# The cell's last gate and the output's last addition in another place, and another order of the first scores, in a one-core attention and recurrence kernel

**Profile.** How to read it: one execution, slowest core, us unless ns; L and a number is a source line. 1 busy time by engine, 2 the same in 40 slices (tenths; PEclk the granted TensorE clock), 3 DMA queues, 4 the chain that set the end, 5 groups by cost and what they waited for, 6 DMA issues and landing times.

```text
span 890.5 us, 15128 instructions
## 1 busy us (share of the span) xinstructions
PE 846.6 (95%) x5431; PEld 497.6 (56%) x5431; DVE 529.0 (59%) x687; ACT 450.4 (51%) x585; POOL 568.3 (64%) x299
## 2 busy tenths in 40 slices
PE   6989999999999999999999999999999999999997
PEld 4555566555656545655656645665556645665442
DVE  6676765566466646666466646666466646666422
ACT  5456465455545524555555525555455525555430
POOL 4637684376567647776567647776567647776465
PEclk9899999999999999999999999999999999999999
DMA  8000000000000000000000000000000000000000
GB/s 236 1 1 1 25 1 1 1 14 26 2 14 14 1 25 12 1 13 24 1 13 13 1 24 13 1 13 24 1 13 13 1 24 13 1 14 1 2 25 12
DMA packets 28491, 14.22 MB, mean 16 GB/s; under 512 B 11154, under 2 KB 26032, under 8 KB 28464
## 3 DMA queue, kind: packets, MB, share of 16 engines
q1 hardware_dynamic: 28416, 13.84, 5.4%
q10 hardware_dynamic: 48, 0.02, 0.0%
HBM read 6.83 MB, written 2.10 MB: 10 GB/s over the span
## 4 chain that ended last, share of the span: by engine, by line
PE 86%; DVE 8%; issue 2%; ACT 2%; POOL 2%; DMA 0%; DVEq 0%; POOLq 0%; ACTq 0%
PE st L863 19%; PE misc L879 13%; PE pv L879 9%; PE st L796 9%; PE mx L844 8%; PE st L871 6%; PE mx L905 6%; PE st L898 3%; DVE NM L592 3%; PE pv L796 2%; PE misc L779 2%; PE misc L796 2%; PE pv L779 1%; DVE KL L578 1%; PE mx L779 1%
## 5 line engine op out<-in xcount | busy, mean ns | idle before, releaser
L592 DVE TENSOR_REDUCE NM<-mx 128x2 f32<-128x1024 f32 x256 | 313.9, 1226 | 183.2 <-PE mx L844 183.1
L426 ACT ACTIVATE probs<-st 128x1024 f32<-128x1024 f32 x256 | 256.8, 1027 | 71.5 <-PE st L871 64.9
L309 POOL TENSOR_TENSOR PSUMK<-probs 128x1024 f32<-128x1024 f32 x64 | 153.4, 2397 | 217.8 <-ACT probs L426 217.8
L315 POOL TENSOR_TENSOR PSUMK<-PSUMK,probs 128x1024 f32<-128x1024 f32 x64 | 152.8, 2387 | 6.1
L322 POOL TENSOR_TENSOR PSUMK<-PSUMK,probs 128x1024 f32<-128x1024 f32 x64 | 152.6, 2385 | 6.1
L879 PE MATMUL misc<-probs,VALL 128*64 128x512 f32 x512 | 125.7, 600 | 12.5 <-DVE RES L638 9.5
L879 PE MATMUL pv<-probs,VALL 128*64 128x512 f32 x512 | 125.2, 608 | 0.2 <-DVE RES L563 0.2
L844 PE MATMUL mx<-KH,QH 64*128 64x512 f32 x512 | 108.0, 415 | 6.7 <-DVE NM L592 6.0
L863 PE MATMUL st<-QH,KH 64*128 64x512 f32 x512 | 105.3, 405 | 0.6 <-ACT probs L426 0.6
L863 PE MATMUL st<-QL,KH 64*128 64x512 f32 x512 | 102.0, 393 | 0.0
L863 PE MATMUL st<-QH,KL 64*128 64x512 f32 x512 | 102.0, 392 | 0.0
(11 more groups left out here) (183 smaller groups left out, 1221.0 us busy)
## 6 DMA issues: line engine op xcount, KB each, us to landing
XSH<-XH SPq DMA_DIRECT2D x8, 256.0 KB, 2.4
XSL<-XL SPq DMA_DIRECT2D x8, 256.0 KB, 2.4
RES<-in_L_attn_data_dram SPq DMA_DIRECT2D x8, 256.0 KB, 2.8
out_dram<-RES SPq DMA_DIRECT2D x8, 256.0 KB, 2.3
RX<-R SPq DMA_DIRECT2D x112, 2.0 KB, 1.7
probs<-in_L_attn_W_qkv_dram SPq DMA_DIRECT2D x3, 512.0 KB, 5.6
AT<-in_L_attn_data_dram SPq DMA_DIRECT2D x2, 512.0 KB, 7.1
MROW<-TM SPq DMA_DIRECT2D x62, 4.0 KB
```

What stands on the lines that cost most here:

```text
L309: nc.gpsimd.tensor_tensor(PSUMK[:, s % 2, :, :], e[:, :, 0, :], e[:, :, 1, :], ALU.add).then_inc(sum_part, 1)
L315: nc.gpsimd.tensor_tensor(PSUMK[:, s % 2, :, :], PSUMK[:, s % 2, :, :], probs[:, s % 2, :, 2, :], ALU.add).then_inc(sum_part, 1)
L426: nc.scalar.activation(probs[:, s % 2, :, u, :], st[:, u % 2, :, :], ACT.Exp, scale=SCALE).then_inc(exp_done, 1)
L592: nc.vector.tensor_reduce(NM[:, 0:4 * TB].rearrange("p (h a b) -> p h a b", h=2, a=2)[:, :, s % 2, b], mx[:, :, :], AX.X, ALU.max, negate= ...
```

**Starting point.**

| what | value |
|---|---|
| measured time | 889.63 us, median of three runs |
| profiled execution | 892.3 us, its span 890.5 us |
| TensorE matmuls busy | 846.6 us, 95% of the span |
| VectorE / ScalarE / GpSimd busy | 529.0 / 450.4 / 568.3 us |
| granted TensorE clock, mean | 0.994 |
| the same from 20 to 30 us | 0.66 |
| chain that ended last | TensorE 86%, VectorE 8% |

**Task.**

```python
xn = layernorm(x)
# attention
qkv = xn @ W_qkv + b_qkv                       # 128 -> 3 * 1024, 16 heads of 64
attention = softmax(q @ k.T / 8)               # per batch and head, 512 x 512
a = (attention @ v) @ W_out + b_out
# cell: 8 steps (the batches), the 512 rows side by side
ft = sigmoid(xt @ wf.T + c @ uf.T + bf)
it = sigmoid(xt @ wi.T + c @ ui.T + bi)
gt = tanh(xt @ wc.T + c @ uc.T + bc)
c = ft * c + it * gt
h = tanh(xn @ wo.T + c_final @ uo.T + bo)      # the last gate, of every batch
out = x + a + h
```

**Modification.** In every later batch, TensorE's last gate goes from the end of the stretch j = 0 to the stretch j = 1, directly ahead of the output projection; ScalarE's `tanh_h` and TensorE's wait for it move along. At j = 2 VectorE does `finish` after the low parts of the first of the two new pairs, no longer after both, the copied maxima and the divisors; the last batch keeps the old place.

In the first batch, the bias product is split in two around the fourth maxima block. Only one of the four value projections stays ahead of the first scores, and three move behind the projections of pair 3. The maxima and scores of the first pairs are in another order, and the statistics of batches 3 to 7 (`moments`) are cut into `spread` and `aggregate` and laid elsewhere between the maxima.

```diff
--- before.py
+++ after.py
@@ -99,7 +99,7 @@
         misc = ctx.enter_context(nc.psum_tensor("misc", [P, L], f32))
 
 
-        first_v = [pv[:, :], misc[:, :], pv[:, :], misc[:, :]]
+        first_v = [misc[:, :], pv[:, :], misc[:, :], pv[:, :]]
         first_q = [st[:, 0, 0, :], st[:, 1, 0, :], pv[:, :], st[:, 0, 0, :]]
         first_k = [st[:, 0, 1, :], st[:, 1, 1, :], misc[:, :], st[:, 0, 1, :]]
         q_banks, k_banks = [st[:, 0, 0, :], st[:, 1, 0, :]], [st[:, 0, 1, :], st[:, 1, 1, :]]
@@ -449,11 +449,8 @@
             for k in range(2):
                 hi_gates(k)
             deviation(1, 3)
-            for tb in range(2):
-                evac_v(tb + 1, 0, tb, first_v[tb])
             nc.scalar.activation(spare[:, 1:2], epst[:, :], ACT.Exp)
-            for tb in range(2, TB):
-                evac_v(tb + 1, 0, tb, first_v[tb])
+            evac_v(1, 0, 0, first_v[0])
             act.wait_ge(bias_half, 1)
             for i in range(3):
                 act.wait_ge(wl_done[i], 1)
@@ -487,6 +484,8 @@
                     if first and j == 0:
                         hi_q(3, 3, first_q[3])
                         hi_k(3, 3, first_k[3])
+                        for tb in range(1, TB):
+                            evac_v(tb + 1, 0, tb, first_v[tb])
                         evac_values(t, j)
                         act.wait_ge(gw_lo, 2)
                     if first:
@@ -504,7 +503,7 @@
                             hi_k(t + 4 + k, s + 4 + k, k_banks[k])
                     if first:
                         recur(s + 1)
-                    if j == 0 and not first:
+                    if j == 1 and not first:
                         tanh_h(n - 1)
                     if last and j == 3:
                         tanh_h(N - 1)
@@ -521,13 +520,19 @@
         def _(dve):
             nc.vector.memset(epst[:, :], EPS).then_inc(eps_set, 1)
 
-            def moments(n):
+            def spread(n, blocks=range(TB)):
                 dve.wait_ge(ld_x[(n - 1) // 2 if n < 5 else 2] if n else ld_x0, 16)
-                for b in range(TB):
+                for b in blocks:
                     nc.vector.bn_stats(stats[:, n, b, :], x_all[:, n, b, :]).then_inc(bn_part, 1)
+
+            def aggregate(n):
                 for b in range(TB):
                     dve.wait_ge(bn_part, TB * n + b + 1)
                     nc.vector.bn_aggr(mv[:, n, b, :], stats[:, n, b, :]).then_inc(bn_done, 1)
+
+            def moments(n):
+                spread(n)
+                aggregate(n)
 
             def invert(k, n0, n1):
 
@@ -657,25 +662,25 @@
             maxima(0, 0, 2)
             lo_q(1, 1, first_q[1])
             maxima(0, 0, 3)
+            dve.wait_ge(bias_fold, 1)
+            nc.vector.tensor_tensor(bfin[:, :], pv[:, 0:1], bcol[:, B_OUT:B_OUT + 1], ALU.add).then_inc(bias_fin, 1)
             dve.wait_ge(first_turned, 1)
             nc.vector.tensor_copy(TM[:, :], mx[0:4 * TB, 0, 0:P]).then_inc(first_tm, 1)
             lo_k(1, 1, first_k[1])
-
-            dve.wait_ge(bias_fold, 1)
-            nc.vector.tensor_tensor(bfin[:, :], pv[:, 0:1], bcol[:, B_OUT:B_OUT + 1], ALU.add).then_inc(bias_fin, 1)
             invert(1, 1, 3)
 
             maxima(1, 1, 0)
             lo_state(0, state)
             maxima(1, 1, 1)
-            moments(3)
-            moments(4)
+            spread(3, (0, 1))
             maxima(1, 1, 2)
             lo_q(2, 2, first_q[2])
             maxima(1, 1, 3)
             lo_k(2, 2, first_k[2])
             dve.wait_ge(d_first, 32)
             take_max(0)
+            spread(3, (2, 3))
+            aggregate(3)
 
             def step(n, first, last):
                 for j in range(STRETCHES):
@@ -695,13 +700,20 @@
                         forget(s)
                         lo_x(s + 1)
                         if j == 0:
-                            moments(5)
+                            moments(4)
                         admit(s)
                         update(s)
                     if first and j == 0:
                         maxima(2, 2, 2)
+                        spread(5, (0, 1))
                         maxima(2, 2, 3)
-                    if coming:
+                        spread(5, (2, 3))
+                        maxima(3, 3, 0)
+                        aggregate(5)
+                        maxima(3, 3, 1)
+                        spread(6, (0, 1))
+                        maxima(3, 3, 2)
+                    elif coming:
                         for b in range(TB - 1):
                             maxima(t + 3, s + 3, b)
                     if first:
@@ -712,14 +724,13 @@
                         for k in range(2):
                             lo_q(t + 4 + k, s + 4 + k, q_banks[k])
                             lo_k(t + 4 + k, s + 4 + k, k_banks[k])
+                            if j == 2 and not first and k == 0:
+                                finish(n - 1)
                     if first:
                         forget(s + 1)
                         if s + 2 < N:
                             lo_x(s + 2)
                         admit(s + 1)
-                    if first and j == 0:
-                        for m in range(6, N):
-                            moments(m)
                     if not first and j != 1 and coming:
                         take_max(STRETCHES * n + j + 1)
                     if not first:
@@ -727,15 +738,20 @@
                             fill_divisors(n, j, t, a)
                     if j == 1 and not first:
                         join(n - 1)
-                    if j == 2 and not first:
+                    if j == 2 and not first and not ahead:
                         finish(n - 1)
                     if first or j == 1:
                         take_max(STRETCHES * n + j + 1)
                     if first:
                         update(s + 1)
+                        if j == 0:
+                            spread(6, (2, 3))
+                            aggregate(6)
                         lo_state(s + 2)
                     if first and j < 3:
                         divisors(t, s, mx[:, 1, :], t + 1)
+                        if j == 0:
+                            moments(7)
                         divisors(t + 1, s + 1, mx[:, 0, :], t + 2)
                     elif last and j == 3:
                         divisors(t, s, mx[:, 1, :], PAIRS - 1)
@@ -941,18 +957,24 @@
             for k in range(2):
                 turn_gates(k)
             score_maxima(0, 0, 2)
+
+            def fold_bias(pairs):
+                for c in pairs:
+                    last = nc.tensor.matmul(pv[:, 0:1], WO[:, c, :], bcol[:, B_V + c:B_V + c + 1],
+                                            start=(c == 0), stop=(c == PAIRS - 1))
+                if c == PAIRS - 1:
+                    last.then_inc(bias_fold, 1)
+
+            pe.wait_ge(ld_wo, 16)
+            pe.wait_ge(gw_hi, 1)
+            pe.wait_ge(gw_raw, 1)
+            fold_bias(range(4))
+            score_maxima(0, 0, 3)
+            fold_bias(range(4, PAIRS))
             pe.wait_ge(wl_done[2], 1)
-            for tb in range(2):
-                pe.wait_ge(gw_hi, tb + 1)
-                pe.wait_ge(gw_raw, tb + 1)
-                project_v(0, tb, XH[:, 0, :], XL[:, 0, :], first_v[tb])
-            score_maxima(0, 0, 3)
-            pe.wait_ge(ld_wo, 16)
-            pe.wait_ge(v_evac, 1)
-            for c in range(PAIRS):
-                last = nc.tensor.matmul(pv[:, 0:1], WO[:, c, :], bcol[:, B_V + c:B_V + c + 1],
-                                        start=(c == 0), stop=(c == PAIRS - 1))
-            last.then_inc(bias_fold, 1)
+            pe.wait_ge(gw_hi, 2)
+            pe.wait_ge(gw_raw, 2)
+            project_v(0, 0, XH[:, 0, :], XL[:, 0, :], first_v[0])
             pe.wait_ge(pads_nm, 1)
             turn_first()
             pe.wait_ge(ones_set, 1)
@@ -983,18 +1005,16 @@
                         scores(0, 0, 0, 0, (0, 1, 2))
                         pe.wait_ge(q_lo, 2)
                         pe.wait_ge(k_lo, 2)
-                        scores(0, 0, 0, 1, (0, 1, 2))
+                        scores(0, 0, 0, 1, (0,))
+                        score_maxima(1, 1, 1)
+                        scores(0, 0, 0, 1, (1, 2))
                         pe.wait_ge(bias_fin, 1)
-                        project_v(0, 2, XH[:, 0, :], XL[:, 0, :], first_v[2])
-                        score_maxima(1, 1, 1)
-                        pe.wait_ge(v_evac, 2)
-                        project_v(0, 3, XH[:, 0, :], XL[:, 0, :], first_v[3])
+                        project(0, 2, 0, q_done, first_q[2])
                         scores(0, 0, 0, 0, (3,))
                         scores(0, 0, 0, 1, (3,))
-                        pe.wait_ge(v_evac, TB)
-                        project(0, 2, 0, q_done, first_q[2])
+                        score_maxima(1, 1, 2)
+                        pe.wait_ge(v_evac, 1)
                         project(0, 2, DIM, k_done, first_k[2])
```

(15 more changed lines are left out.)

**After the run.** New time over old: 0.9754, so faster.

The changed kernel takes 869.15 us (median of four runs, 868.57 to 870.61), against 890.37 us for the kernel before in the same comparison. That is 21.2 us less. The ratio on record is 0.9754, with a 95% interval of 0.9739 to 0.9769; the quotient of the two medians, 0.9762, lies inside that interval. The prediction was 870.3 us. The profiled execution took 870.61 us, its span 868.8 us.

What follows compares the result with a forecast made beforehand. The prediction took TensorE to bound the kernel, busy for 846.6 of the 890.5 us span. Its terms summed as 889.6 - 9 - 9 - 1.5 = 870 us; it forecast 870.3 us, range 867.0 to 874.5.

Steps and rivals of the forecast that it cites:

- The gate fills the wait ahead of the projection: At j = 1 in seven later batches, the last gate's matmuls run inside the 1.3 us maxima wait: 9 us gained.
- The last addition ahead of the second low parts: At j = 2 in six later batches, the addition starts 2.7 us earlier and TensorE's wait goes: 9 us gained.
- What the two moves delay costs nothing: Later batches: projection about 0.3 us later, tanh where ScalarE is idle; second low parts 0.65 us later, borne by readers.
- The strongest way to the slower side: Low clock stretches over new start waits, GpSimd's sums lag in every batch: about 893 us; slower had chance 0.02.
- The first batch's order gives 1.5 us: First exponentials some 2 us sooner, two new evacuation waits, shorter DL waits: together -1.5 us, give or take 2.

**Why the prediction was right, and where it was off.**

**The main cause.** TensorE bounds the kernel, and its list lost one wait in each of the seven later batches (ahead of the output projection) and a second one in six of them (ahead of the values that follow the last addition). With these two moves alone and the first batch in its old order the kernel took 868.36 us (ratio 0.9756), and the full change took 869.15 us (ratio 0.9754), so the gain of 21.2 us comes from the two moves, to within about 1 us (below). Counted in the traces, seven times 1.58 us and six times 1.78 us are 21.7 us. Alone, the gate's move gave 12.2 us (878.65 against 890.89 us) and the last addition's move 10.3 us (880.57 us). Together that is 22.5 us: the two add up, as two separate gaps in one list do.

**The gate fills the wait ahead of the projection: right, a little too small.** The prediction took 1.3 us for each of seven batches, 9 us, because the gate's 1.6 us would end about 0.3 us after the wait. In the traces the projection starts 1.72 us behind the start of the last maxima matmuls before the change (313.49 to 315.21 us) and 1.83 us behind it with the gate in between (308.44 to 310.27 us): 0.1 us later, not 0.3. The projection itself is 0.1 us shorter (7.03 instead of 7.13 us), so j = 1 gives nothing back. The full 1.58 us per batch remains, 11.1 us by the traces. That the wait pays, and not that j = 0 is rid of the gate, is shown by the kernel that put the gate behind the projection: 890.71 us against 890.89 us, ratio 0.999, with the 1.33 us wait still in its trace (at the same clock it was some 1.5 us faster, 0.22 us per batch, against 1.58 us in the wait).

**The last addition ahead of the second low parts: right, a little too small.** The prediction took 1.5 us for each of six batches, 9 us, the idle time that the trace shows in brackets. The distance between starts tells more. Before, the odd pair's values start 3.42 us after the last group of the even pair's values (346.86 to 350.28 us), now 1.55 us after (341.82 to 343.37 us): 1.87 us per batch, of which the kernel kept 1.78 us. With the addition only 1.21 us earlier, 7.3 us came, six times 1.21 us, and the trace still showed 0.36 us of wait.

**Why both were too small.** A bracket counts from the listed end of the last matmul, and a next one that doesn't wait starts ahead of that end: the even pair's last values end at 341.82 + 1.88 = 343.70 us by the row, and the next matmul starts at 343.37 us, 0.33 us sooner. 1.54 us in the bracket and this 0.33 us are the 1.87 us. At the projection the same thing is smaller and explains only a part: the gate starts at 308.76 us, 0.08 us ahead of the listed end of the maxima (308.44 + 0.40 us). The rest is that the gate took 1.51 us there (308.76 to 310.27 us) and not 1.59, and that the projection behind it was 0.1 us shorter. The page Perfetto Trace Analysis of the Trainium skill, in its section Tensor Engine Instruction, says that the profiler estimates a matmul's end rather than observing it; these rows agree, since back-to-back matmuls here start 0.24 us apart (309.81 and 310.05 us) with 0.40 us listed for the first. The page TensorE: Matmul & The Clock Gate of the Trainium skill, in its section Step-by-step: what each phase is for, says that one matmul's drain overlaps the next one's fill; the same 0.24 and 0.40 us fit that.

**What the two moves delay costs nothing: right.** Counted from the first KL of the stretch, the second pair's low parts run 0.6 us later and end at 343.81 us, and the sums that wait for them start at 345.35 us. The tanh of the gate starts at 310.48 us, where ScalarE has nothing else to do, 7 us before its reader. The strongest way to the slower side, that GpSimd's sums would lag behind the shortened stretches and the low clock would stretch over the new waits, didn't come: TensorE's wait for those sums was 0.3 us in one place before and 0.4 us in one place after, and the granted clock from 20 to 30 us was 0.66 before and 0.83 after.

**The first batch's order gives 1.5 us: too much.** No gain of it shows in the times. The full change took 869.15 us and the same without the new order 868.36 us. The new order alone took 892.34 against 890.89 us (ratio 1.001 to 1.0029), but its ten runs had a lower mean granted clock, 0.993 or 0.994, than all but two of the nineteen runs of the kernel before. At the same clock the two kernels take the same time within 0.5 us: medians of 891.94 us at 0.994 and 892.58 us at 0.993 with the new order, single runs of 892.36 and 892.43 us without it. The same holds for the other pair: a straight line between 867.17 us at 0.998 and 871.88 us at 0.992, by estimate, puts the kernel with the two moves alone at 869.5 us at 0.995, where the full change took 869.15, 869.16 and 870.61 us.

The single pieces came as read: the wait for DL shrank from 1.51 to 0.23 us, waits for evacuated values of 0.68 and 1.19 us appeared, and the first exponentials started at 28.98 instead of 30.66 us. But those exponentials didn't bound the stretch: the gates of the first cell step started later, at 41.87 instead of 40.71 us (41.32 us with the new order alone, where the bias load was not late). What was mis-sized is this term: ScalarE's early start of some 2 us was counted as a gain of TensorE's list, and it was spent in the new waits. With the new order alone the second stretch began at 71.51 instead of 72.20 us, both at a granted clock of 0.66 from 20 to 30 us: the 0.7 us of this one pair of executions, 0.9 us by the end of their spans (889.6 and 890.5 us), is the most that speaks for it.

**How much of the closeness is luck.** The terms add up to 870.1 us, the forecast was 870.3 us, and 869.15 us came. The two moves were sized 3.7 us too small together (18 against 21.7 us) and the first batch's order about 1.5 us too large; the two misses partly cancel.

**What stays open.** Whether the new order itself lowers the clock when it stands alone. All its ten runs had 0.993 or 0.994, but the full change starts with the same list and had 0.995 and 0.996, and the kernel with the gate behind the projection starts with the old list and had 0.992 to 0.994 in six of ten runs. Nothing here separates the order from the chance of when the clock falls.

**What to carry to other kernels.**

Where the bounding engine waits at a fixed place in every round for another engine's last result, look in its own list for work that is ready and stands where nothing waits. Moved into the wait it was free here (11 to 12 us); moved just behind the wait it gave 1.5 us by the traces and nothing that the medians show. Size the gain by the distance between the starts of two matmuls with and without the wait, not by the bracket, which was 0.08 us short at one place here and 0.33 us at the other. Take a reordering that only lets another engine start sooner as zero until the bounding engine's own list shows a wait gone and no new one in its place. And before a difference of 1 or 2 us is put down to a change, compare runs with the same granted clock: here 1.5 us, clear of noise by the times alone, was not there at the same clock.

**What was not expected of the hardware.**

The clock's low stretch near the start came and went with no change of the work before it. From 20 to 30 us the granted clock was 0.66 in the profile of the kernel before and 1.00 with both moves and the same first batch; both had the first maxima at 13.66 us, and the second stretch began at 72.20 us in the one and at 69.51 us in the other, 2.7 us sooner. It was 0.66 with only the first batch's order changed, and 0.83 in the profile of the full change, whose first batch has the same list:

```profile
20.00:30.00 10.00, 9.02 (x47) 6.00 (x46) 7.65 (x13) 3.51 (x7) 5.48 (x6) 0.83 0.01 2
```

(The columns are the stretch, its length, the busy time of TensorE's matmuls, its weight loads, VectorE, ScalarE and GpSimd, and then the granted clock, the DMA share and GB/s.) From 24 to 26 us the clock was 0.50, the lower level of 1.2 GHz, in the kernel before, in the one with only the first batch's order changed and in the full change. In the kernel before it fell at about 22.5 us (1.00 from 22.2 to 22.4 us, 0.57 from 22.4 to 22.6 us, 0.50 from there): TensorE had just run the sixteen one-column matmuls of the bias product (20.40 to 22.35 us) and was turning the first maxima; its idle 0.6 us came behind the fall, up to 23.48 us. With both moves alone it did the same at almost the same times, and the clock stayed at 1.00, which is 2.4 GHz, all along:

```profile
20.00:30.00 10.00, 9.35 (x54) 6.36 (x56) 7.55 (x25) 5.23 (x8) 3.93 (x6) 1.00 0.01 3
```

Over nineteen runs of one kernel the mean clock went from 0.993 to 0.998 and the span from 890.6 to 887.6 us, 3 us that no edit made. The page TensorE: Matmul & The Clock Gate of the Trainium skill, in its section What's actually happening, says that the number of matmuls at the low clock at a kernel's start changes between runs of one kernel; the spans here change between runs too, by the mean clock of each.
